# The remainders of a three-way bf16 split, moved from GpSimd to TensorE and ScalarE

## The edit

A float32 matmul with the identity puts dt (or dt\*x) into the bank psR, and a bf16 matmul with the negated identity subtracts hi there. ScalarE reads mid from the bank, another bf16 matmul subtracts mid, and ScalarE reads lo. GpSimd's eight subtractions per chunk are gone. The bank is shared with the results (`project_out`), and in the chunked phase with `center`, so its users now take turns. `parts` is doubled, most of the slots are set anew, and `twice` is empty.

```diff
     "chunked": dict(
-        center=0, square=1, var0=2, normalize=2, affine=5, keep=18,
-        held=(7, 8), conv0=7, conv1=9, step0=12, gate0=16, gate1=16, step1=20, bsel0=24, csel0=28,
-        lost0=11, addlog0=12, addrelu0=13, scale0=14, takehi0=16, takehi1=17, takemid0=19, takemid1=21,
-        lost1=23, addlog1=24, addrelu1=25, scale1=27, takehi2=30, takehi3=32, takemid2=34, takemid3=36,
-        hi0=18, hi1=19, mid0=21, mid1=22, hi2=32, hi3=34, mid2=36, mid3=38,
-        ygate0=22, ygate1=6, out=13, result=15, twice=(1, 3, 4, 5, 17, 19, 21, 23, 25, 27, 29, 31)),
+        center=0, square=1, var0=2, normalize=2, affine=5, keep=26,
+        held=(7, 8), conv0=7, conv1=9, step0=12, gate0=16, gate1=16, step1=18, bsel0=24, csel0=28,
+        lost0=11, addlog0=12, addrelu0=13, scale0=14, lost1=16, addlog1=17, addrelu1=18, scale1=20,
+        hi0=18, resa0=19, mid0=20, resb0=20, lo0=21, hi1=19, resa1=21, mid1=22, resb1=22, lo1=23,
+        hi2=23, resa2=24, mid2=25, resb2=25, lo2=26, hi3=25, resa3=27, mid3=28, resb3=28, lo3=29,
+        stack0=23, stack1=33, ygate0=22, ygate1=6, out=10, result=12, twice=()),
...
             def stack_up(m, p, b):
 
-                need(eng, lo_ready, 4 * m + 2 * b + 2)
+                at_slot, chunk = plan[f"stack{b}"] % UNITS, m - 1 + plan[f"stack{b}"] // UNITS
+                if isinstance(chunk, int) and chunk < 0:
+                    need(eng, r_drained, turn(f"rest{2 * b + 1}", m) + 1)
+                else:
+                    wait_drained(eng, f"rep{at_slot + LEAD}", chunk)
...
-            def take_hi(m, p, i):
-                b, q = i // 2, i % 2
-                need(eng, hi_ready, 4 * m + i + 1)
-                need(eng, mid_ready, 4 * m + i - 1)
-                eng.tensor_tensor(rest[:, q, :], steps_x[:, b, q, :], parts[:, 0, q, :],
-                                  ALU.subtract).then_inc(rest_ready, 1)
-
-            def take_mid(m, p, i):
-                need(eng, mid_ready, 4 * m + i + 1)
...
-                eng.tensor_tensor(parts[:, 2, i % 2, :], rest[:, i % 2, :], parts[:, 1, i % 2, :],
-                                  ALU.subtract).then_inc(lo_ready, 1)
...
             def part_mid(m, p, i):
-                need(eng, rest_ready, 4 * m + i + 1)
-                eng.activation(parts[:, 1, i % 2, :], rest[:, i % 2, :], ACT.Copy).then_inc(mid_ready, 1)
+                need(eng, r_filled, turn(f"rest{i}", m) + 1)
+                eng.activation(parts[:, i // 2, 1, i % 2, :], psR[:, :], ACT.Copy).then_inc(mid_ready, 1)
+
+            def part_lo(m, p, i):
+                need(eng, rest_filled, 4 * m + i + 1)
+                eng.activation(parts[:, i // 2, 2, i % 2, :], psR[:, :], ACT.Copy).then_inc(r_drained, 1)
...
             def project_out(m, p):
                 need(eng, y_ready, 2 * m + 2)
-                if layer3:
-                    need(eng, scaled, min(m + 3, CHUNKS) if isinstance(m, int) else m + 3)
-                need(eng, r_drained, m)
+                need(eng, r_drained, turn_out(m))
...
+            def remainder(m, p, i):
+                b, q = i // 2, i % 2
+                need(eng, hi_ready, 4 * m + i + 1)
+                need(eng, r_drained, turn(f"rest{i}", m))
+                eng.matmul(psR[:, :], W["eye"], steps_x[:, b, q, :], start=True, stop=False, skip_group_check=True)
+                eng.matmul(psR[:, :], negb[:, :], parts[:, b, 0, q, :], start=False, stop=True,
+                           skip_group_check=True).then_inc(r_filled, 1)
+
+            def remainder_mid(m, p, i):
+                need(eng, mid_ready, 4 * m + i + 1)
+                eng.matmul(psR[:, :], negb[:, :], parts[:, i // 2, 1, i % 2, :], start=False, stop=True,
+                           skip_group_check=True).then_inc(rest_filled, 1)
```

More of the change, by code:

```diff
@@ L36 @@
         held=(0,), conv0=0, conv1=1, step0=3, step1=16, gate0=20, gate1=20, bsel0=24, csel0=28,
[L37 to L40, removed]
+        lost0=3, addlog0=4, addrelu0=5, scale0=7, lost1=17, addlog1=18, addrelu1=20, scale1=22,
@@ L41 @@
+        hi0=10, resa0=13, mid0=14, resb0=15, lo0=16, hi1=13, resa1=17, mid1=18, resb1=19, lo1=20,
+        hi2=25, resa2=27, mid2=28, resb2=29, lo2=30, hi3=28, resa3=31, mid3=32, resb3=33, lo3=34,
+        stack0=20, stack1=34, ygate0=22, ygate1=6, out=11, result=12, twice=()),
     "backward": dict(
         held=(0,), conv0=0, conv1=1, step0=3, step1=16, gate0=20, gate1=20, bsel0=24, csel0=28,
-        lost0=3, addlog0=4, addrelu0=5, scale0=7, takehi0=9, takehi1=11, takemid0=13, takemid1=15,
@@ L44 @@
-        lost1=17, addlog1=18, addrelu1=20, scale1=22, takehi2=24, takehi3=26, takemid2=28, takemid3=30,
-        hi0=11, hi1=13, mid0=15, mid1=17, hi2=26, hi3=28, mid2=30, mid3=32,
-        ygate0=22, ygate1=6, out=13, result=12, twice=(4, 5, 7, 8, 9, 11, 12, 15, 17, 19, 21, 23, 25, 27, 29, 31)),
+        lost0=3, addlog0=4, addrelu0=5, scale0=7, lost1=17, addlog1=18, addrelu1=20, scale1=22,
+        hi0=10, resa0=13, mid0=14, resb0=15, lo0=16, hi1=13, resa1=17, mid1=18, resb1=19, lo1=20,
+        hi2=25, resa2=27, mid2=28, resb2=29, lo2=30, hi3=28, resa3=31, mid3=32, resb3=33, lo3=34,
@@ L47 @@
+        stack0=20, stack1=34, ygate0=22, ygate1=6, out=11, result=10, twice=()),
     "chunked": dict(
-        center=0, square=1, var0=2, normalize=2, affine=5, keep=18,
-        held=(7, 8), conv0=7, conv1=9, step0=12, gate0=16, gate1=16, step1=20, bsel0=24, csel0=28,
-        lost0=11, addlog0=12, addrelu0=13, scale0=14, takehi0=16, takehi1=17, takemid0=19, takemid1=21,
-        lost1=23, addlog1=24, addrelu1=25, scale1=27, takehi2=30, takehi3=32, takemid2=34, takemid3=36,
-        hi0=18, hi1=19, mid0=21, mid1=22, hi2=32, hi3=34, mid2=36, mid3=38,
@@ L61 @@
               "wz": 256, "wb": 256, "wc": 256, "bdt": 2, "convb": 2, "dskip": 256, "alog": UNITS, "wout": 256,
-              "fold": 128}
+              "fold": 128, "eye": 128}
 MAMBA1_COLS = MAMBA_COLS
@@ L164, in bank, with turn @@
         return spot(name, m if isinstance(m, int) else 2 + p) % 2
-    def turn_out(m):
[L169 to L173, removed]
+    users = {"out": 2 * UNITS + plan["out"], **{f"rest{i}": plan[f"resa{i}"] for i in range(4)}}
+    if layer3:
+        users["center"] = plan["center"]
+    starts = sorted((UNITS * (m - 1) + at_slot, name, m) for name, at_slot in users.items() for m in range(CHUNKS))
+    turns = {(name, m): k for k, (_, name, m) in enumerate(starts)}
+    def turn(name, m):
+        if isinstance(m, int):
+            return turns[name, m]
+        return len(users) * m + turns[name, 10] - 10 * len(users)
+    def turn_out(m):
+        return turn("out", m)
     def turn_center(m):
-        return m if isinstance(m, int) and m < 2 else 2 * m - 2
+        return turn("center", m)
     with ExitStack() as ctx:
@@ L214, in mamba_phase @@
         steps_x = sb("steps_x", [C, 2, 2, T])
-        rest = sb("rest", [C, 2, T])
-        parts = sb("parts", [C, 3, 2, T], BF16)
+        parts = sb("parts", [C, 2, 3, 2, T], BF16)
+        negb = sb("negb", [C, 128], BF16)
         stack = sb("stack", [96, 2, 4, 2, T], BF16)
@@ L251, in mamba_phase @@
         rstd_ready = sem("rstd_ready")
-        scaled = sem("scaled")
         xhat_ready = sem("xhat_ready")
@@ L265, in mamba_phase @@
         hi_ready = sem("hi_ready")
-        rest_ready = sem("rest_ready")
+        rest_filled = sem("rest_filled")
         mid_ready = sem("mid_ready")
-        lo_ready = sem("lo_ready")
         stacked = [sem(f"stacked{b}") for b in (0, 1)]
@@ L341, in load_addend @@
                 if not isinstance(m, int) or m >= 2:
-                    need(eng, r_drained, m - 1)
+                    need(eng, r_drained, turn_out(m - 2) + 1)
                 eng.dma_start(yadd[p][:, :], addend_dram[:, bass.ds(start, T)]).then_inc(add_loaded[p], 16)
             def stack_up(m, p, b):
-                need(eng, lo_ready, 4 * m + 2 * b + 2)
+                at_slot, chunk = plan[f"stack{b}"] % UNITS, m - 1 + plan[f"stack{b}"] // UNITS
[3 more added lines that the diff above has]
+                    wait_drained(eng, f"rep{at_slot + LEAD}", chunk)
                 for part in range(3):
@@ L350, in stack_up @@
                         eng.dma_start(stack[32 * part:32 * part + 32, b, r, :, :],
-                                      parts[32 * r:32 * r + 32, part, :, :]).then_inc(stacked[b], 16)
+                                      parts[32 * r:32 * r + 32, b, part, :, :]).then_inc(stacked[b], 16)
             def store(m, p):
                 start = token0(m)
-                need(eng, r_drained, m + 1)
+                need(eng, r_drained, turn_out(m) + 1)
                 eng.dma_start(out_dram[:, bass.ds(start, T)], yout[p][:, :]).then_inc(stored[p], 16)
@@ L391, in _ @@
             eng.memset(hs[:, :, 0:1] if rev else hs[:, :, T - 1:T], 0.0).then_inc(consts, 1)
-            eng.wait_ge(wconv_ready, 3 + 2 * TAPS)
+            eng.wait_ge(wconv_ready, 4 + 2 * TAPS)
             eng.wait_ge(wdt_filled, 1)
```

(47 more changed lines are left out.)

## The computation

```python
xc = silu(conv(x @ W_in))
dt = softplus(dt_r @ W_dt + b_dt)
def step(h, inp):
    dt_t, B_t, C_t, x_t = inp
    dA = exp(dt_t[:, :, None] * A)
    h = dA * h + (dt_t * x_t)[:, :, None] * B_t[:, None, :]
    y = einsum('bds,bs->bd', h, C_t)
    return h, y
```

## Where the time went without the edit

| | us |
|---|---|
| time, median of 3 runs (25355.9 to 25366.09) | 25358.17 |
| the profiled execution's own time | 25358.77 |
| its span | 25357.1 |
| VectorE busy | 22546.6 (89%) |
| TensorE busy, matmuls | 20833.7 (82%) |
| GpSimd busy | 18242.7 (72%) |
| ScalarE busy | 15649.8 (62%) |
| granted TensorE clock, mean | 0.919 of full speed |

### Its profile

One profiled execution on the slowest core, in us unless ns is written; L12 is line 12 of the kernel. 1 busy time (PEld: TensorE's weight loads), 2 busy tenths in 40 slices (PEclk: granted clock), 3 DMA queues, 4 the chain that ended last, 5 costly groups with the idle time before them and its releaser, 6 DMA issues. The chain is left out here.

```text
span 25357.1 us, 442842 instructions
## 1 busy us (share of the span) xinstructions
PE 20833.7 (82%) x104302; PEld 7898.7 (31%) x104302; DVE 22546.6 (89%) x27363; ACT 15649.8 (62%) x24791; POOL 18242.7 (72%) x15394
## 2 busy tenths in 40 slices
PE   7888788888888888887888888888778888888887
PEld 4444444443222222222222222222432222222222
DVE  7777777788999999998999999999868888888988
ACT  4555455514666666666666666666766666666666
POOL 0000111115999999998999999999758888888888
PEclk9999999999999999998888888888889999999999
DMA  5555788742111111111111111111341111111111
GB/s 84 85 85 78 84 84 84 78 101 68 35 36 36 36 36 36 35 37 35 39 39 39 39 39 39 39 39 38 99 132 32 32 31 32 32 31 31 32 32 30
DMA packets 1444871, 1299.49 MB, mean 51 GB/s; under 512 B 638384, under 2 KB 1060528, under 8 KB 1443312
## 3 DMA queue, kind: packets, MB, share of 16 engines
q1 hardware_dynamic: 1436384, 1259.61, 25.5%
q0 software_dynamic: 7056, 25.69, 0.2%
HBM read 303.02 MB, written 206.05 MB: 20 GB/s over the span
## 5 line engine op out<-in xcount | busy, mean ns | idle before, releaser
L442 POOL TENSOR_TENSOR chunked_hc<-chunked_hs,chunked_cc 128x512 f32<-128x512 f32 x3136 | 3945.2, 1279 | 721.5 <-PE chunked_psY L812 368.4
L442 POOL TENSOR_TENSOR backward_hc<-backward_hs,backward_cc 128x512 f32<-128x512 f32 x3136 | 3939.7, 1273 | 279.7 <-DVE backward_hs L661 251.2
L442 POOL TENSOR_TENSOR forward_hc<-forward_hs,forward_cc 128x512 f32<-128x512 f32 x3136 | 3923.0, 1270 | 174.1 <-DVE forward_hs L664 148.3
L664 DVE TENSOR_TENSOR_SCAN chunked_hs<-chunked_da,chunked_hs,chunked_psX 128x512 f32<-128x512 f32 x3136 | 3974.4, 1270 | 0.0
L661 DVE TENSOR_TENSOR_SCAN backward_hs<-backward_da,backward_hs,backward_psX 128x512 f32<-128x512 f32 x3136 | 3971.7, 1269 | 0.0
L664 DVE TENSOR_TENSOR_SCAN forward_hs<-forward_da,forward_hs,forward_psX 128x512 f32<-128x512 f32 x3136 | 3968.9, 1268 | 0.0
L561 ACT ACTIVATE backward_da<-backward_psD,backward_decay 128x512 f32<-128x512 f32 x3136 | 2078.0, 684 | 1143.1 <-PE backward_psD L791 1064.9
L649 DVE TENSOR_TENSOR chunked_psX<-chunked_bb,chunked_psX 128x512 f32<-128x512 f32 x3136 | 2119.0, 678 | 735.5 <-PE chunked_psX L799 694.1
L561 ACT ACTIVATE forward_da<-forward_psD,forward_decay 128x512 f32<-128x512 f32 x3136 | 2071.3, 684 | 1012.2 <-PE forward_psD L791 966.5
L561 ACT ACTIVATE chunked_da<-chunked_psD,chunked_decay 128x512 f32<-128x512 f32 x3136 | 2066.2, 683 | 943.1 <-PE chunked_psD L791 914.1
L649 DVE TENSOR_TENSOR backward_psX<-backward_bb,backward_psX 128x512 f32<-128x512 f32 x3136 | 2109.0, 675 | 187.4 <-PE backward_psX L799 173.5
(11 more groups left out here) (342 smaller groups left out, 44672.7 us busy)
## 6 DMA issues: line engine op xcount, KB each, us to landing
ah_st<-ah_parts SPq DMA_DIRECT2D x1344, 112.0 KB, 4.4
av_st<-av_parts SPq DMA_DIRECT2D x1344, 112.0 KB, 4.7
forward_stack<-forward_parts SPq DMA_DIRECT2D x2352, 64.0 KB, 2.0
backward_stack<-backward_parts SPq DMA_DIRECT2D x2352, 64.0 KB, 2.0
chunked_stack<-chunked_parts SPq DMA_DIRECT2D x2352, 64.0 KB, 2.0
le_hin<-h_att SPq DMA_DIRECT2D x28, 1120.0 KB, 5.8
le_vin<-v_att SPq DMA_DIRECT2D x28, 1120.0 KB, 5.8
forward_xin<-x SPq DMA_DIRECT2D x98, 257.0 KB, 2.8
```

The lines of the kernel that those rows point to most:

```text
L442: eng.tensor_tensor(hc[:, u % SUMS, :], hs[:, u, :], cc[p][:, :], ALU.mult).then_inc(c_done, 1)
L664: eng.tensor_tensor_scan(hs[:, u, :], da[:, u % DECAYS, :], source[:, :], hs[:, u, T - 1:T], ALU.mult, ALU.add).then_inc(scan_done, 1)
```

## Measured

New time over old: 1.0597, so slower.

| | before | after |
|---|---|---|
| time, median of 4 runs, us | 25360.98 (25355.9 to 25366.09) | 26871.1 (26859.62 to 26907.83) |
| ratio, 95% interval | | 1.0597 (1.0583 to 1.0611) |
| span of the profiled execution, us | 25357.1 | 26858.0 |
| forward: its first VectorE instruction to that of backward, us | 5913.7 | 5953.6 |
| backward and the two layers behind it, to the first VectorE instruction of chunked, us | 6838.7 | 6841.6 |

The change made the kernel 6% slower. Of the 1501 us between the two spans, 1440 lie in the chunked phase, 14.7 us a chunk; forward lost 40 us and backward 3, and 18 lie ahead of forward, where the change alters nothing.

A forecast was written before the change was run, and what follows sets the result against it. VectorE was taken to bound the three scan phases. Gains of about 60 us each forward and backward and 120 us chunked took 240 us from 25358, giving 25120 us, between 24740 and 25480.

The forecast's parts named there:

- its idle time of 1108 us: Three scan phases: VectorE idles 185.6 us forward, 187.4 backward, 735.5 chunked, nearly all waiting for TensorE's replica in psX.
- the parts come earlier: Chunked phase: earlier parts and copies into stack remove TensorE's 143.0 us wait for those copies, gaining about 120 us.
- VectorE's lead buffers: New chain: four psX banks and eight decays should cover most waits between ScalarE and TensorE; no separate size given.
- forward and backward gain about 60 us each: Forward and backward scan phases: about 60 us faster each, as parts come earlier without GpSimd's subtractions.
- the added matmuls: TensorE, each chunk: four float32 and eight bf16 matmuls, some 5 us, about what the doubles took and a little more.
- the strongest way to slower: Chunked convolutions: half-speed clock without doubles, 7.2 us more a chunk, half felt by VectorE, about 25600 us; any slowdown 0.30.

## Review

### Why the prediction was wrong

The main cause, shown: in the chunked phase TensorE stands in waits for ScalarE inside the new chain (hi, remainder, mid, remainder, lo, next remainder), its clock falls with them, and so it is late with the replicas that VectorE's scan needs. Its waits for mid and for lo were 647.3 and 181.0 us, and none existed before. With these two waits cut, and every matmul and copy left in place (mid and lo then being copies of dt and dt\*x), the chunked phase fell from 8036.0 to 7058.6 us and its granted clock rose from 0.85 to 0.91; about half of the 977 us was TensorE's idle time and half its busy time. With nothing changed but the slots of the chunked phase, so that half of the matmuls that subtract mid stand one slot behind the copy they wait for, the kernel took 26071.92 us instead of 26871.1 (1.0275 of the time before instead of 1.0597).

The 1440 us of the chunked phase divide as follows, one step after another. Cutting the waits for mid and lo gave 977 us. Letting TensorE go without the wait for hi as well gave 163 us more (119 by the medians, each beside the kernel before). Leaving out the remainder matmuls, and with them a wait of 134.9 us for GpSimd's dt that had come in the place of that for hi, gave 37 us (62 by the medians). 262 us are left with all that gone, and they stay open: the other new slots, ScalarE's four more copies and the clock, 0.88 in that run against 0.93 before the change, may each have a part, and no run tells them apart.

Point by point:

- That VectorE bounds the three scan phases, and its idle time of 1108 us is what can be won: right as a bound on the gain. Nothing in it bounds a loss: the idle time of the chunked phase went from 735.5 to 1949.0 us.
- That the parts come earlier, and TensorE's wait of 143.0 us for the copies into `stack` is won: the wait did go, and it was repaid nearly six times, by 828 us of waits for ScalarE's parts.
- That ScalarE and TensorE wait for each other in the new chain, but VectorE's lead buffers, four psX banks and eight decays, should cover most of that: this is the step that failed. It put the chain's waits at nothing in the sum, without a reason from the trace: the chain was named but not laid out slot by slot when it was set aside. Covering takes TensorE running ahead of VectorE, and in one chunk of the trace a wait of 2.84 us, one of 1.08 us and a clock at half speed, all within 7 us, used that up; VectorE's wait grew to 2.56 us behind them. The diff had the sign: in the chunked phase the copy of mid and the matmul that needs it stand in the same slot four times out of four, and in that chunk ScalarE was still in a softplus of six operations when the first remainder was ready; in forward they stand one slot apart. Forward, with the same chain, waited 96.9 us for mid and 1.1 for lo.
- That forward and backward gain about 60 us each, a term that no row gave: wrong in size and sign, though small. Forward took 40 us more and backward 3; the same forward code took 5931.6 to 5953.6 us in five kernels, against 5913.7 in the one trace of before, so its loss is some 18 to 40 us. GpSimd was rid of 9.3 us a chunk, but VectorE's waits for psX stayed, 147.8 us in forward before and 165.2 after. Forward's remainders also waited 87.9 us for ScalarE to read the results out of the shared bank; no run shows how much of the loss that is.
- That the added matmuls, some 5 us a chunk, take about what the doubles took: the size holds, the comparison doesn't. At full clock the next matmul started 0.86 us behind a float32 one and 0.22 behind a bf16 one, which makes 5.2 us for four and eight, an estimate from one chunk, but 2.6 us for twelve doubles. It mattered little: leaving them out altogether gave 37 to 62 us in 98 chunks.
- That the strongest way to slower was a clock that falls without doubles, ahead of the convolutions, for 25600 us: the clock did fall, from 0.93 to 0.85 in the chunked phase, but not mainly for that reason, nor at that place. The kernel before ran at 0.92 and at 0.9993 of its time when its doubles were taken out. The kernel after kept its time, at 1.0597 of before, when they were put back, though its clock rose to 0.89. ScalarE's wait for the convolution hardly moved (583.2 to 567.8 us). With the waits for mid and lo cut, and still nothing doubled, the clock was 0.91. But the waits aren't all that sets it: with the remainder matmuls left out as well it was 0.88, in a shorter phase. The price of that rival was also far too low, because it had no term for the waits.

The busy shares gave no warning: TensorE was 82% busy before and 81% after, in a span 6% longer. The Trainium skill ("Perfetto Trace Analysis", Identifying the Most-Contended Engine) says that the share of time busy with matmuls is no good measure of how near TensorE is to its roofline. The trace agrees that it says little here: in the chunked phase TensorE spent some 10% of its time in waits for mid and lo (8.4 of 82 us a chunk, 828 and 8036 us divided by 98), and it was the engine that VectorE waited for, by 1898.2 us.

### What to carry to other kernels

Work moved from a slack engine into a chain between two engines that work in order is priced by its round trips, not by its busy time: lay out, slot by slot, what each engine has queued ahead of the instruction that the other waits for, and put at least one slot between a producer on one engine and its consumer on the other (one slot took most of the wait away here, not always all of it). Count the users of a bank before sharing it, as each one's reader becomes the next one's wait. If the clock of TensorE has fallen, look first at what it waited for, but judge by the time: without the remainder matmuls the chunked phase ran at 0.88 and was shorter than with them at 0.92. Filler matmuls are worth a test in both directions.

### What was not expected of the hardware

The doubled matmuls, sixteen or twelve a chunk, made no measurable difference to the kernel they were put into (25378.0 us without them, 25388.29 with them beside it, ratio 0.9993). In the kernel after the change they did raise the granted clock of the chunked phase (0.85 to 0.89), which shortened it by 159 us, but forward took 95 us and backward with what follows it 54 us longer; in forward the clock over most of the phase was 0.94 without them and 0.95 with them. The kernel's time stayed at 1.0597 of before. So what the higher granted clock gave in one phase was lost in the others.
